# On-chip identity, partial loads of x and wq, and a fused negated score operation, in a fused attention and FFN kernel on 8 cores

### What does this kernel compute?

```python
q = einsum("btd,od->bto", x, Wq)            # 8 heads of 64; k, v: 4 heads
q, k = rope(rms(q, q_scale), pos), rope(rms(k, k_scale), pos)
k_blocks = k_blocks.at[blk, :, off, :].set(k)     # rows that several tokens may write: the last one counts
k_all = k_blocks[block_tables]
scores = einsum("bghtd,bgsd->bghts", qg, k_all) * 256 ** -0.5
scores = where(kpos <= pos and kpos > pos - 256, scores, -inf)
p = softmax(scores)
x + ffn(einsum(p, v_all) @ Wo.T)
```

### Which lines change?

The identity and a second matrix that picks the first lane of each page are no longer loaded as part of `cst`: GpSimd writes differences of indices (`iota`), and VectorE compares them with zero. A row of integers that was in `cst` moves to the first load. `cst` shrinks from 313 to 169 columns and is waited for later. The loads of x and wq go in two and three parts, interleaved, and the projections of both tiles' queries follow them part by part; seven of the eight matmuls now stand ahead of the first tokens' transpose, where six stood, and the eighth stands right behind that transpose. In the score operation the scores are multiplied by the negated RMS factor (prepared once for each tile), the mask is added and the minimum taken in one VectorE instruction, so the small VectorE instruction that made the exponential's bias goes, and the exponential's scale is the constant -1. The filler matmuls are of 136 columns and not of 313; their counts change; the ones within the pairs of heads from the third on go, with their wait. The transpose of the second tile's queries moves from the head of pair 3 to behind the values in pair 2, and three small items of ScalarE and VectorE go one round earlier.

```diff
@@ -36,7 +36,7 @@
 HH = HEADS // HALVES
-PAIRS, LAST_QUERIES = HEADS // 2, 3
+PAIRS, LAST_QUERIES = HEADS // 2, 2
 SM = 4
@@ -44,7 +44,7 @@
 SLOTS = EARLY + MIDDLE
-WARM_UP = 20
+WARM_UP = 12
 PREP = 5
@@ -68,9 +68,9 @@
-C_TAB, C_KVR, C_KVO, C_KVA, C_LANE, C_SLOT, C_BASE, N_INT = np.cumsum([0, NBLK, 1, 1, B, KT, 2, 1]).tolist()
-
-C_ID, C_SEL, C_ORD, C_INV, C_EIGHT, C_SIGN, C_QS, C_KS, N_CST = np.cumsum([0, P, B, B, HALF, B, 1, HD, HD]).tolist()
+C_TAB, C_KVR, C_KVO, C_KVA, C_LANE, C_SLOT, C_BASE, C_ORD, N_INT = np.cumsum([0, NBLK, 1, 1, B, KT, 2, 1, B]).tolist()
+
+C_INV, C_EIGHT, C_SIGN, C_QS, C_KS, N_CST = np.cumsum([0, HALF, B, 1, HD, HD]).tolist()
@@ -100,7 +100,8 @@
         iin, own, cst, ffn = sb("iin", [P, N_INT], I32), sb("own", [P, NBLK], I32), sb("cst", [P, N_CST]), sb("ffn", [P, N_FFN])
-        ident = cst[:, C_ID:C_ID + P]
+        squares = sb("squares", [P, P + B])
+        ident, starts = squares[:, 0:P], squares[:, P:P + B]
         neg_half = sb("neg_half", [P, H])
@@ -143,7 +144,8 @@
         pt = [sa(f"pt{i}", [P, KQ * P]) for i in range(SM)]
-        mx, shift, den, rden = [sa(n, [P, HEADS]) for n in ("mx", "shift", "den", "rden")]
+        least, den, rden = [sa(n, [P, HEADS]) for n in ("least", "den", "rden")]
+        turned = sa("turned", [P, TT, H])
         rstd = sa("rstd", [P, KT + TT, H])
@@ -180,7 +182,7 @@
         base_f = sp_("base_f", [P, 1])
-        slots_i = sp_("slots_i", [P, NBLK], I32)
+        slots_i, apart = sp_("slots_i", [P, NBLK], I32), sp_("apart", [P, P + B], I32)
         found = sp_("found", [P, 2, NBLK])
@@ -281,9 +284,10 @@
             sp.dma_start(iin[:], ints).then_inc(ints_in, 16)
-            sp.dma_start(xT_raw[:], xT).then_inc(x_in, 16)
-            for i in range(2):
-                sp.dma_start(wq_raw[:, 2 * i:2 * i + 2, :], wq[:, 2 * i:2 * i + 2, :]).then_inc(wq_in[i], 16)
+            for i, ks in enumerate((slice(0, 1), slice(1, 2), slice(2, KD))):
+                if i < 2:
+                    sp.dma_start(xT_raw[:, 2 * i:2 * i + 2, :], xT[:, 2 * i:2 * i + 2, :]).then_inc(x_in[i], 16)
+                sp.dma_start(wq_raw[:, ks, :], wq[:, ks, :]).then_inc(wq_in[i], 16)
             for i in range(2):
@@ -322,17 +326,19 @@
         def _(pool):
+            nc.gpsimd.memset(ones[:], 1.0).then_inc(consts, 1)
+            nc.gpsimd.iota(apart[:, 0:P], pattern=[[1, P]], base=0, channel_multiplier=-1).then_inc(numbered, 1)
+            nc.gpsimd.iota(apart[:, P:P + B], pattern=[[PAGE, B]], base=0, channel_multiplier=-1).then_inc(numbered, 1)
             nc.gpsimd.iota(slots_i[:], pattern=[[1, NBLK]], base=0, channel_multiplier=0).then_inc(numbered, 1)
-            nc.gpsimd.memset(ones[:], 1.0).then_inc(consts, 1)
             nc.gpsimd.memset(neg_half[:], -0.5).then_inc(consts, 1)
 ...
-            pool.wait_ge(cst_in, 16)
+            pool.wait_ge(ident_ready, 1)
             pool.wait_ge(key_ready, 1)
             nc.gpsimd.tensor_scalar(spread[:, CAND:CAND + P], ident, key_f[:, 0:1], 1.0, ALU.mult, ALU.mult).then_inc(spread_ready, 1)
-            nc.gpsimd.tensor_scalar(spread[:, CAND + P:], cst[:, C_SEL:C_SEL + B], key_f[:, 1:2], 1.0, ALU.mult, ALU.mult).then_inc(spread_ready, 1)
+            nc.gpsimd.tensor_scalar(spread[:, CAND + P:], starts, key_f[:, 1:2], 1.0, ALU.mult, ALU.mult).then_inc(spread_ready, 1)
@@ -555,9 +561,9 @@
             def exp(n):
-                row, h, i = KT + n // H, n % H, n % SM
-                act.wait_ge(shift_ready, n + 1)
-                nc.scalar.activation(sm[i][:], sm[i][:], ACT.Exp, bias=shift[:, n:n + 1], scale=rstd[:, row, h:h + 1],
+                i = n % SM
+                act.wait_ge(sc_free, n + 1)
+                nc.scalar.activation(sm[i][:], sm[i][:], ACT.Exp, bias=least[:, n:n + 1], scale=-1.0,
                                      accum_out=den[:, n:n + 1]).then_inc(exp_ready, 1)
@@ -584,9 +590,9 @@
                     exp(i)
+                if i == LAST_KEYS:
+                    key_high(KT - 1)
                 if i == LAST_KEYS + 1:
-                    key_high(KT - 1)
-                if i == LAST_KEYS + 3:
                     query_high(1)
@@ -644,6 +650,8 @@
+            dve.wait_ge(numbered, 2)
+            nc.vector.tensor_scalar(squares[:], apart[:], 0, None, ALU.is_equal).then_inc(ident_ready, 1)
             dve.wait_ge(ints_in, 16)
@@ -662,16 +670,16 @@
-            dve.wait_ge(numbered, 1)
+            dve.wait_ge(numbered, 3)
             pages = [then(look_up(i, page_f[:, i:i + 1], iin[:, C_TAB:C_TAB + NBLK], val[:, i:i + 1])) for i in range(2)]
 ...
-            dve.wait_ge(cst_in, 16)
+            dve.wait_ge(ident_ready, 1)
             until(pages[1])
             nc.vector.tensor_scalar(spread[:, 0:P], ident, val[:, 0:1], None, ALU.mult).then_inc(spread_ready, 1)
-            nc.vector.tensor_scalar(spread[:, P:CAND], cst[:, C_SEL:C_SEL + B], val[:, 1:2], None, ALU.mult).then_inc(spread_ready, 1)
+            nc.vector.tensor_scalar(spread[:, P:CAND], starts, val[:, 1:2], None, ALU.mult).then_inc(spread_ready, 1)
             until(offset)
@@ -694,7 +702,7 @@
             for i, at in enumerate(edges):
-                firsts = then(nc.vector.tensor_tensor(first[:, i * B:i * B + B], c_key[:, at], cst[:, C_ORD:C_ORD + B], ALU.subtract))
+                firsts = then(nc.vector.tensor_tensor(first[:, i * B:i * B + B], c_key[:, at], iin[:, C_ORD:C_ORD + B], ALU.subtract))
             until(limits)
@@ -739,6 +747,7 @@
             batch = then(nc.vector.tensor_copy(gb_f[:], gb_i[:]))
+            dve.wait_ge(cst_in, 16)
             weights_low(0)
@@ -850,6 +859,10 @@
+
+            def turn_scales(t):
+                dve.wait_ge(q_rstd, t + 1)
+                nc.vector.tensor_scalar(turned[:, t, :], rstd[:, KT + t, :], -1.0, None, ALU.mult).then_inc(scales_turned, 1)
@@ -871,25 +884,22 @@
             query_low(0)
+            turn_scales(0)
 ...
             def score(n):
-                row, h, i = KT + n // H, n % H, n % SM
+                h, i = n % H, n % SM
                 dve.wait_ge(sc_ready, n + 1)
                 if h == 0:
+                    dve.wait_ge(scales_turned, n // H + 1)
                     dve.wait_ge(mask_ready, n // H + 1)
 ...
                     dve.wait_ge(pT_ready, n - SM + 1)
-                nc.vector.tensor_tensor_reduce(out=sm[i][:], in0=sc_bank[n % 4][:, 0:KQ * P], in1=mask[n // H][:], scale=1.0,
-                                               scalar=-BIG, op0=ALU.add, op1=ALU.max, accum_out=mx[:, n:n + 1]).then_inc(sc_free, 1)
-
-                dve.wait_ge(sc_free, n + 1)
-                if h == 0:
-                    dve.wait_ge(q_rstd, n // H + 1)
-                nc.vector.tensor_scalar(shift[:, n:n + 1], mx[:, n:n + 1], rstd[:, row, h:h + 1], -1.0, ALU.mult, ALU.mult).then_inc(shift_ready, 1)
+                nc.vector.tensor_tensor_reduce(out=sm[i][:], in0=sc_bank[n % 4][:, 0:KQ * P], in1=mask[n // H][:], scale=turned[:, n // H, h:h + 1],
+                                               scalar=BIG, op0=ALU.add, op1=ALU.min, accum_out=least[:, n:n + 1]).then_inc(sc_free, 1)
@@ -939,10 +949,12 @@
                     scale_keys(KT - 1)
+                if i == LAST_KEYS + 1:
+                    key_low(KT - 1, slice(0, G // 2))
                 if i == LAST_KEYS + 2:
-                    key_low(KT - 1, slice(0, G // 2))
-                if i == LAST_KEYS + 3:
                     query_low(1)
+                if i == H - 1:
+                    turn_scales(1)
                 if i in FULL_ROUNDS:
@@ -999,16 +1011,16 @@
                 for _ in range(times):
-                    nc.tensor.matmul(bank[:, 0:N_CST], ident, cst[:], start=True, stop=True)
-
-            pe.wait_ge(cst_in, 16)
-            keep_busy(kv_bank[0], 2)
+                    nc.tensor.matmul(bank[:, 0:P + B], ident, squares[:], start=True, stop=True)
+
+            pe.wait_ge(ident_ready, 1)
+            keep_busy(kv_bank[0], 5)
 ...
             def project_queries(t, ks):
-                pe.wait_ge(x_in, 16)
                 at = slice(t * P, t * P + P)
                 for k in ks:
-                    pe.wait_ge(wq_in[k // 2], 16)
+                    pe.wait_ge(x_in[k // 2], 16)
+                    pe.wait_ge(wq_in[min(k, 2)], 16)
                     mm = nc.tensor.matmul(q_bank[t][:], xT_raw[:, k, at], wq_raw[:, k, :], start=(k == 0), stop=(k == KD - 1))
@@ -1053,11 +1065,12 @@
-            project_queries(0, range(KD))
-
-            project_queries(1, range(2))
+            for k in range(KD - 1):
+                project_queries(0, range(k, k + 1))
+                project_queries(1, range(k, k + 1))
+            project_queries(0, range(KD - 1, KD))
             transpose_tokens(0)
-            project_queries(1, range(2, 3))
+            project_queries(1, range(KD - 1, KD))
             project_rows(0, range(2))
@@ -1066,17 +1079,15 @@
             transpose_queries(0)
-            project_queries(1, range(3, 4))
```

(32 more changed lines are left out.)

### What did one profiled run look like?

How to read it: one execution, slowest core, us unless ns; L and a number is a source line. 1 busy time by engine, 2 the same in 40 slices (tenths; PEclk the granted TensorE clock), 3 DMA queues, 4 the chain that set the end, 5 groups by cost and what they waited for, 6 DMA issues and landing times.

```text
span 130.0 us, 2239 instructions; the slowest of 8 cores (128.6 to 130.0 us)
## 1 busy us (share of the span) xinstructions
PE 121.0 (93%) x748; PEld 100.9 (78%) x748; DVE 104.7 (81%) x250; ACT 69.7 (54%) x199; POOL 60.8 (47%) x65
## 2 busy tenths in 40 slices
PE   5959989968999997999999999999999999999990
PEld 5955358846666885888998899999999999988870
DVE  0449999599689838889889887999999999999132
ACT  4001567998485987998794366444444444243010
POOL 2020675898997044865078043333433664643000
PEclk9999999999999999999999999999999999999999
DMA  4899649229999941999910000056475530000004
GB/s 89 166 193 397 177 120 189 101 36 321 231 296 325 340 162 40 285 252 295 387 42 0 3 0 0 10 170 164 150 177 166 158 145 0 0 0 5 0 0 161
DMA packets 5627, 18.69 MB, mean 144 GB/s; under 512 B 656, under 2 KB 1296, under 8 KB 5232
## 3 DMA queue, kind: packets, MB, share of 16 engines
q1 hardware_dynamic: 4848, 16.69, 43.6%
q0 software_dynamic: 480, 1.57, 4.8%
q10 hardware_dynamic: 288, 0.29, 1.0%
HBM read 18.03 MB, written 0.52 MB: 143 GB/s over the span
## 4 chain that ended last, share of the span: by engine, by line
PE 74%; DVE 10%; DMA 8%; issue 3%; ACT 1%; DVEq 0%; ACTq 0%
PE bank L985 49%; PE bank L1130 8%; DMA cst<-csts 6%; PE bank L1100 4%; PE bank L1002 4%; PE bank L1112 4%; DMA xg<-x_rows,id_i 3%; PE bank L1199 1%; DVE found L662 1%; DVE qm L789 1%; PE bank L1043 1%; PE bank L1021 1%; PE bank L1053 1%; ACT xgTH L488 1%; DVE krot L783 1%
## 5 line engine op out<-in xcount | busy, mean ns | idle before, releaser
L435 POOL TENSOR_TENSOR low<-full,high 128x512 fp32r<-128x512 f32 x16 | 21.0, 1315 | 31.1 <-ACT high L577 31.1
L577 ACT ACTIVATE high<-full 128x512 fp32r<-128x512 f32 x32 | 19.6, 631 | 22.4 <-DVE full L920 22.4
L925 DVE TENSOR_TENSOR low<-full,high 128x512 fp32r<-128x512 f32 x16 | 23.9, 1494 | 0.0
L985 PE MATMUL bank<-x1H,high 128*128 128x256 f32 x64 | 18.4, 287 | 0.0
L985 PE MATMUL bank<-x1H,low 128*128 128x256 f32 x64 | 18.0, 281 | 0.0
L985 PE MATMUL bank<-x1L,high 128*128 128x256 f32 x64 | 17.9, 280 | 0.0
L920 DVE SCALAR_TENSOR_TENSOR full<-int,s_up 128x512 f32<-128x512 int32 x16 | 15.4, 962 | 0.0
L985 PEld LDWEIGHTS bank<-x1H,high 128*128 128x128 f32 x64 | 12.1, 188 | 1.0 <-POOL low L435 0.5
L985 PE MATMUL bank<-high,x2H 128*128 128x512 f32 x32 | 12.6, 395 | 0.0
L985 PE MATMUL bank<-high,x2L 128*128 128x512 f32 x32 | 12.6, 395 | 0.0
L985 PE MATMUL bank<-low,x2H 128*128 128x512 f32 x32 | 12.6, 394 | 0.0
(11 more groups left out here) (172 smaller groups left out, 282.5 us busy)
## 6 DMA issues: line engine op xcount, KB each, us to landing
int<-w_steps SPq DMA_DIRECT2D x16, 512.0 KB, 10.4
wq_raw<-wq SPq DMA_DIRECT2D x2, 512.0 KB, 9.7
wkv_raw<-wkv SPq DMA_DIRECT2D x2, 512.0 KB, 11.5
upB_raw<-up_b SPq DMA_DIRECT2D x1, 1024.0 KB, 10.1
s_up<-s_up_in SPq DMA_DIRECT2D x1, 1024.0 KB, 13.0
wo_raw<-wo SPq DMA_DIRECT2D x1, 1024.0 KB, 7.6
xT_raw<-xT SPq DMA_DIRECT2D x1, 512.0 KB, 7.0
xo<-x_own SPq DMA_DIRECT2D x1, 512.0 KB, 15.8
```

The source lines that it names most:

```text
L435: nc.gpsimd.tensor_tensor(low_w, full_w, high_w.bitcast(F32), ALU.subtract).then_inc(low_up, 1)
L577: nc.scalar.activation(half_of(slots[j % SLOTS][HIGH], half), half_of(slots[j % SLOTS][FULL], half), ACT.Copy).then_inc(high, 1)
L925: nc.vector.tensor_tensor(low_w, full_w, high_w.bitcast(F32), ALU.subtract).then_inc(low_dn, 1)
L985: mm = nc.tensor.matmul(dst, w, m, start=(first and i == 0), stop=(last and i == len(pairs) - 1))
```

### How long did it take before?

| what | value |
|---|---|
| median of the timed runs | 132.28 us (132.23 to 145.98, 3 runs) |
| the profiled execution's own time | 131.91 us |
| its span in the profile | 130.0 us (cores 128.6 to 130.0) |
| TensorE busy | 121.0 us, 93% |
| VectorE busy | 104.7 us, 81% |
| ScalarE busy | 69.7 us, 54% |
| GpSimd busy | 60.8 us, 47% |
| granted TensorE clock, mean of each core | 0.996 to 1.0 |
| chain that ended last | TensorE 74%, VectorE 10%, DMA 8%, issue 3% |

### Did it help?

Change in run time: -3.4%.

| | before | changed |
|---|---|---|
| median of the timed runs | 132.29 us | 127.74 us (127.51 to 127.89) |
| ratio | | 0.9656, 95% interval 0.9637 to 0.9675 |
| the profiled execution's own time | 131.91 us | 127.89 us |
| span of the slowest core | 130.0 us (core 1) | 126.1 us (core 7) |
| median span of the eight cores | 129.5 us | 124.7 us |

The changed kernel is 4.5 us (3.4%) faster.

A forecast was written before the change was run, and what follows sets the result against it. It took cst and wkv loads to limit the start, VectorE's keys the first scores, VectorE and ScalarE the pairs without fillers, TensorE the unchanged feed-forward: 1.5 + 1.0 + 3.0 = 5.5, less 0.3; 132.3 - 5.2 = 127.1 us, between 125.0 and 129.9.

The forecast's parts named there:

- new waits: Allowance in the sum for waits that the change adds: 0.3 us taken off the 5.5 us gain.
- The term for the pairs: Pairs of heads: fillers gone, lighter score operation and a shorter step from score to exponential in two pairs give 3.0 us.
- the step that VectorE ends the gain: Last four pairs: without fillers the 15.90 us shrink by about 2.0 us before VectorE and ScalarE bound them.
- The bound from busy time: Last four pairs: VectorE busy 13.88 and ScalarE 13.52 of 15.90 us, so about 2.0 us can come off.
- The term for the start: Start: no wait for cst, indices and gather 2.8 us earlier, of which 1.5 us arrives, limited by wkv's third part.
- The way to a slower kernel: Scores and output projection: without fillers TensorE's clock falls for some 18 us, adding 9 us, about 136 us; slower: chance 0.04.
- The term ahead of the first scores: Before the first scores: query matmul leaves, filler shortens and moves, VectorE's keys set the pace; 1.0 of 1.9 us gained.

### Why the forecast total held, with two of its terms off

The forecast was 127.1 us, and 127.74 us was measured. Its three terms were 1.5 us at the start, 1.0 us ahead of the first scores and 3.0 us in the pairs of heads, less 0.3 us for new waits. Measured in the profiles they are a loss of 0.6 us (other kernels with the same start put it between that and a gain of 0.4), a gain of 1.0 us and one of 4.2 us.

**The main cause is in the stretch of scores.** From the first score matmul to the last values it fell from 30.18 to 25.97 us, the same on all cores, and this 4.2 us is nearly the whole of the 4.5 us measured. It is made of three parts that were separated:

- Fillers. With the six filler matmuls of pairs 2 to 7 alone left out of the kernel before, the stretch took 28.04 us, 2.1 us less. With fillers put back into the changed kernel it took 29.66 us, 3.7 us more, though these fillers were 0.17 us longer each, 1.0 us in all. With them in, everything else of the change leaves 0.5 us in this stretch; the fillers were what set the length of a pair.
- The score operation with the negated factor. Alone it gave 0.2 us (30.00 us), with the fillers gone too the stretch was 27.06 us, 1.0 us less than with only the fillers gone, and the kernel took 128.80 us against 131.87 us. TensorE was busy 15.85 of 15.85 us of the last four pairs, so a lighter VectorE gained nothing there; with the fillers out VectorE was busy 14.22 of 14.74 us, and then it counted. In the changed kernel VectorE is the limit as well: it was busy for 11.75 of 12.00 us from 50 to 62 us, and the chain runs through it there.
- The earlier transpose of the second tile's queries. With it back in its old place pairs 2 and 3 took 6.90 us and not 6.13 us, and 0.64 us of the stretch was lost (26.61 against 25.97 us). A wait of 0.87 us stood again ahead of the first scores of the second tile.

Some 0.45 us in pairs 0 and 1 (5.68 against 6.13 us with the first two parts only) belongs to the rest of the change and was not isolated.

**The term for the pairs was too small, 3.0 against 4.2 us.** The forecast took from the busy times (VectorE 13.88, ScalarE 13.52 of 15.90 us) that the last four pairs could shrink by 2.0 us before these two bound them. They shrank by 1.7 us, so the step that VectorE ends the gain was right and its size near, but in part by luck: the sum took VectorE's busy time as fixed and counted nothing for the dropped bias instruction, and without that part of the change only 1.1 us came off (with the fillers alone left out). What was missed are the pairs ahead of them. Only 1.0 us was counted for pairs 0 to 3, and they gave 2.5 us. A wait of 0.95 us stood in the chain right ahead of pair 4, whose scores are the first to need the second tile's queries; it was not among the terms, although the diff moves just that transpose. (The six fillers were put at 4.2 us; six times 0.72 us is 4.3, and the sum did not use it.)

**The bound from busy time was a little optimistic, too.** VectorE's dequantisation became longer when the pairs moved closer to GpSimd's work. On core 3 of the changed kernel:

```profile
49.61 1.51 DVE L930 SCALAR_TENSOR_TENSOR full<-int,s_up 128x512 f32<-128x512 int32 x1
...
53.12 1.09 DVE L930 SCALAR_TENSOR_TENSOR full<-int,s_dn 128x512 f32<-128x512 int32 x1
...
55.68 1.33 DVE L930 SCALAR_TENSOR_TENSOR full<-int,s_up 128x512 f32<-128x512 int32 x1
...
59.02 0.68 DVE L930 SCALAR_TENSOR_TENSOR full<-int,s_dn 128x512 f32<-128x512 int32 x1
```

GpSimd on the same core at that time:

```profile
47.87 5.80 POOL L428 TENSOR_TENSOR upB<-upB_raw,upB 33x512 fp32r<-33x512 f32 x4
53.81 0.87 POOL L435 TENSOR_TENSOR upA<-ffn,upA 128x192 fp32r<-128x192 f32 x1
54.63 1.83 POOL L435 TENSOR_TENSOR dnA<-ffn,dnA 128x768 fp32r<-128x768 f32 x1
```

The first three fall into GpSimd's work (47.87 to 56.46 us) and take 3.93 us together; the fourth has VectorE alone and takes 0.68 us. In the kernel before the same three took 2.46 us on core 3:

```profile
53.40 0.68 DVE L920 SCALAR_TENSOR_TENSOR full<-int,s_up 128x512 f32<-128x512 int32 x1
...
57.37 0.68 DVE L920 SCALAR_TENSOR_TENSOR full<-int,s_dn 128x512 f32<-128x512 int32 x1
...
60.16 1.10 DVE L920 SCALAR_TENSOR_TENSOR full<-int,s_up 128x512 f32<-128x512 int32 x1
```

There GpSimd stood idle just ahead of 53.7 us and from 57.5 to 58.9 us, and worked at 60.2 us. So about 1.5 us of VectorE was given back in the stage in which it had just become the limit. The Trainium skill, page "SBUF — State Buffer", section "SBUF: two separate sides", says that a VectorE operation with two inputs in SBUF and a GpSimd operation that reads SBUF take one port pair in turn, the other being blocked for the whole instruction. The rows agree, and dequantisation has two such inputs; no run here moved GpSimd's work away, so the cause of these 1.5 us is argued and not shown.

**The term for the start failed.** The step that was right: with the identity made on the chip VectorE no longer waits for cst, its spread of the candidates starts at 5.67 us and not 8.40 us, and the gather is issued 2.3 us earlier on core 0. The step that failed is that this would arrive as 1.5 us at the first product. It rested on two things. One was that wkv's third part would be converted at 15.31 us as before; in the changed kernel this began between 15.95 and 17.21 us. The other was that the seven query matmuls start earlier, with their parts of the loads, and are out of the way by 15.9 us. On five of eight cores they were not: they wait for wq, started between 7.78 and 10.90 us and ended between 14.03 and 18.81 us. On the slowest core they started at 10.90 us, where the slowest core of the kernel before had started its six at 11.00 us, and the transpose of the gathered rows stood right behind their end, after the rows had landed at 17.52 us.

What held up the transpose differs from core to core. On the slowest core and one more it was the query matmuls; on five it was the gather. On core 0 the transpose followed the gather's issue by 7.2 us, not 3.8 us, as the gather ran beside the loads of wq and wkv, with the DMA engines busy for 0.91 to 1.00 of the time from 10 to 16 us; before they were busy for 0.48 to 0.63 of the time from 12 to 16 us. That the loads beside it made the gather slow is read from this, no run took them away.

In the median of cores the first product came at 18.93 us, before at 18.32 us; in two other kernels with the same start at 18.10 and 17.88 us. So the gain was between +0.4 and -0.6 us. With the identity alone, and all loads as before, the first product came 0.75 us earlier on the median core (17.57 us, where four kernels with the old start had 18.10 to 18.33 us), and no gain in the time was resolved (ratio 0.9986, 0.9885 to 1.0086). Loading x and wq whole again in the changed kernel gave 18.05 us, with the query matmuls ahead of the transpose on seven of eight cores. So the split of the loads was not what took the gain away.

**The clock did fall, but not where it was feared.** The way to a slower kernel was that without fillers TensorE's granted clock would drop among the scores. It stayed 1.00 there: even with no filler TensorE was busy 13.84 of 14.16 us. It fell at the start instead. Over the four executions of the changed kernel 12 of 32 cores had a mean clock below 0.991, and their spans had a median of 125.85 us where the other cores had 124.05 us. In the kernel before only 2 of 104 did, at 0.977 and 0.978 and not at the 0.98 to 0.99 of these 12. As the time is the slowest core's, part of the change does not show in it: in the profiled executions the median core gained 4.8 us and the slowest 3.9 us. The slowest core that kept its clock was 1.3, 0.0, 0.6 and 2.2 us shorter than the slowest of all in the four executions, so the falls cost the kernel's time 1.0 us in the mean at most. On core 7 TensorE was idle 2.87 us for wq, the granted clock behind was 0.50, and the query matmuls took 7.90 us against 6.25 us on core 0. Core 2 fell later, at a mean granted clock of 0.62 from 17.0 to 21.5 us, behind a wait of 2.01 us for its gather. Idle time alone does not decide it: core 6 waited 2.60 us for its gather and kept its clock. With whole loads such falls were about as frequent (10 of 32 cores). They do not need the changed kernel's 12 warm-up matmuls, short fillers and earlier query matmuls, either: with the identity alone, and 20 warm-up matmuls and the long fillers as before, 5 of 24 cores had 0.987, where of the kernels with the old start the one before had no such core in 104 and three others had one in 80. What in that part of the change brings them was not tried.

**The term ahead of the first scores held, but part of it was only moved.** From the first product to the first scores it is 15.65 us against 16.68 us, 1.0 us less, as forecast. Which of the moved query matmul and the shorter filler gave it was read from the chains only. The query matmul of 0.86 us that left this place now stands ahead of the first product, and on the cores where the query matmuls hold up the transpose it is paid there. Over both stages together the first scores came at 34.64 us in the median of cores, before at 35.29 us, so of the 2.5 us counted for them, less the 0.3 us for new waits, this profile shows 0.65 us. Three other kernels with the changed start had 33.66 to 33.94 us and three with the old one 34.81 to 35.23 us, which makes it about 1 us, and the kernel with the identity alone had 34.12 us, most of that already.

The miss at the start, 1.1 to 2.1 us, and the 1.2 us too little in the pairs, with the 0.3 us kept back for waits, nearly cancel. That the sum came out near the time is in part luck.

### What carries over to other kernels?

A filler matmul costs time as soon as TensorE has no idle time around it: look for a stage in which TensorE is busy all the time and count the fillers in it. They are worth their length only until the next engine is the limit (4.3 us of fillers gave 2.1 us here), so ask which engine that is: a lighter instruction on it gave 0.2 us while the fillers stood and 1.0 us after. Read the waits in the chain at the very places that the diff moves, even short ones. When a wait on a small load is removed, ask what the large loads behind it do: if they land when they did, the work that needs them does not move, and TensorE stands idle ahead of it; here it then ran at the lower clock on some cores.

### What did the runs show that was not expected?

- The two parts on the pairs gave 2.1 and 0.2 us alone and 3.1 us together.
- The score operation with a factor for each row took 0.61 us where the one with the constant took 0.55 us, and the exponential with a constant scale 0.61 us where the one with a scale for each row took 0.70 us (means of the page: 610 against 551 ns, and 610 against 700 ns). So the multiplication moved from ScalarE to VectorE at about 0.06 us for each head.
- The stages of the pairs agreed within 0.04 us on the eight cores of an execution, before and after, while the first product differed by 0.9 us between the cores before and by 2.0 us after.
